# Where the experts' weights start in on-chip memory: 320 modulo 512 instead of a multiple of 512

**Profiler page.** How to read it: one execution, slowest core, us unless ns; L and a number is a source line. 1 busy time by engine, 2 the same in 40 slices (tenths; PEclk the granted TensorE clock), 3 DMA queues, 4 the chain that set the end, 5 groups by cost and what they waited for, 6 DMA issues and landing times. The chain is left out here.

```text
span 920.2 us, 22781 instructions
## 1 busy us (share of the span) xinstructions
PE 903.5 (98%) x6982; PEld 815.6 (89%) x6983; DVE 694.1 (75%) x1816; ACT 367.3 (40%) x605; POOL 403.9 (44%) x486
## 2 busy tenths in 40 slices
PE   8999999999999999999999999999999999999996
PEld 7798988889898989888898989898888999999996
DVE  6878777787868687777878696877676777777773
ACT  5654544353545445443525454453432222222220
POOL 3654342443425243424434243434242666555554
PEclk9999999999999999999999999999999999999999
DMA  6432413132322324141323223241156888888870
GB/s 216 136 116 70 125 51 120 69 103 90 93 100 93 116 69 125 46 125 69 103 80 103 91 92 126 69 125 47 59 204 144 145 143 143 148 137 135 137 128 1
DMA packets 141992, 98.63 MB, mean 107 GB/s; under 512 B 53136, under 2 KB 133008, under 8 KB 141968
## 3 DMA queue, kind: packets, MB, share of 16 engines
q1 hardware_dynamic: 103584, 62.50, 23.7%
q0 software_dynamic: 15920, 25.32, 12.5%
q10 hardware_dynamic: 22464, 10.51, 4.8%
HBM read 53.29 MB, written 46.43 MB: 108 GB/s over the span
## 5 line engine op out<-in xcount | busy, mean ns | idle before, releaser
L350 PE MATMUL bank<-wexp_hi,xnT_hi 128*128 (+1 forms) x560 | 188.1, 336 | 1.5 <-DVE xnT_lo L1149 1.1
L352 PE MATMUL bank<-wexp_hi,xnT_lo 128*128 (+1 forms) x560 | 185.7, 332 | 0.0
L351 PE MATMUL bank<-wexp_lo,xnT_hi 128*128 (+1 forms) x560 | 185.7, 332 | 0.0
L1227 POOL TENSOR_TENSOR h_lo<-gated,h_hi 128x256 fp32r<-128x256 f32 x128 | 98.7, 792 | 141.2 <-ACT h_hi L709 141.2
L350 PEld LDWEIGHTS bank<-wexp_hi,xnT_hi 128*128 128x128 f32 x560 | 106.3, 190 | 15.1 <-issue 4.6
L352 PEld LDWEIGHTS bank<-wexp_hi,xnT_lo 128*128 128x128 f32 x560 | 106.4, 190 | 10.3
L351 PEld LDWEIGHTS bank<-wexp_lo,xnT_hi 128*128 128x128 f32 x560 | 106.4, 190 | 9.5
L350 PE MATMUL bank<-xnT_hi,win_hi 128*128 128x512 f32 x256 | 102.1, 399 | 0.0
L351 PE MATMUL bank<-xnT_lo,win_hi 128*128 128x512 f32 x256 | 100.4, 392 | 0.0
L352 PE MATMUL bank<-xnT_hi,win_lo 128*128 128x512 f32 x256 | 99.6, 389 | 0.0
L1251 POOL TENSOR_TENSOR res<-res,bo_t 128x256 f32<-128x256 f32 x64 | 49.2, 801 | 112.3 <-DMA res<-x 112.3
(11 more groups left out here) (198 smaller groups left out, 2377.4 us busy)
## 6 DMA issues: line engine op xcount, KB each, us to landing
res<-x SPq DMA_DIRECT2D x16, 512.0 KB, 3.6
out<-res SPq DMA_DIRECT2D x16, 512.0 KB, 2.8
xt<-x SPq DMA_DIRECT2D x15, 512.0 KB, 3.4
xn_d<-xt SPq DMA_DIRECT2D x15, 512.0 KB, 4.9
xt<-xn_d SPq DMA_DIRECT2D x60, 128.0 KB, 2.7
xt<-h_d SPq DMA_DIRECT2D x76, 64.0 KB
xt<-h_d ACTq DMA_DIRECT2D x76, 64.0 KB
kb<-h_d SPq DMA_DIRECT2D x76, 64.0 KB
```

Source lines behind the costliest of these rows:

```text
L350: e.matmul(to, w_hi, m_hi_, start=first_, stop=False, skip_group_check=free)
L351: e.matmul(to, w_hi, m_lo_, start=False, stop=False, skip_group_check=free)
L352: return e.matmul(to, w_lo, m_hi_, start=False, stop=last_, skip_group_check=free)
L1227: ins = pool.tensor_tensor(h_lo[:, j, cols], gated[:, j % 2, cols], h_hi[:, j, cols].bitcast(f32), ALU.subtract)
```

**Starting point.**

| what | value |
|---|---|
| time, median of 3 runs | 922.63 us |
| the profiled execution: its own time | 922.05 us |
| its span in the profile | 920.2 us |
| TensorE matmuls busy (PE) | 903.5 us, 98% |
| TensorE weight loads (PEld) | 815.6 us, 89% |
| VectorE (DVE) | 694.1 us, 75% |
| GpSimd (POOL) | 403.9 us, 44% |
| ScalarE (ACT) | 367.3 us, 40% |
| mean granted TensorE clock | 0.996 of full speed |

**Computes.**

```python
q, k = elu(xn @ Wq + bq) + 1, elu(xn @ Wk + bk) + 1
attn = (q @ (k.T @ v)) / max(q . sum(k), 1e-6) @ Wo + bo   # 16 heads of 16
shared = swiglu(xn @ w_in.T) @ w_out.T
# route: the best of 2 groups, in it the best 2 of 4 experts, weights w_se
h = swiglu(xn @ w1.T)
routed = sum over e of (h * w_se[:, e]) @ w2[e].T
out = x + attn + shared + routed
```

**Change tried.** The experts' weights are declared first, after a margin of 192 bytes, and so begin at 128 + 192 = 320 bytes. Each half is 40960 bytes, 80 x 512, so both halves begin at 320 modulo 512. A second gap of 192 bytes follows, after which all other buffers begin at the offset modulo 512 that they had; their absolute addresses move up, those of the buffers that used to stand ahead of wexp by 81920 bytes. No instruction, wait or transfer is added or taken away.

```diff
         KL = D + 10
-        LINE = 512
-        CONSTS = 128
-        sb("margin", [P, (LINE - CONSTS) // 4], f32)
+        SHIFT = 192
+        sb("margin", [P, SHIFT // 4], f32)
+        wexp_hi, wexp_lo = pair("wexp", [P, W1 + B * UNIT])
+        sb("aside", [P, SHIFT // 4], f32)
         wv_hi, wv_lo = pair("wv", [P, DC, D])
         wq_hi, wq_lo = pair("wq", [P, DC, D])
         win_hi, win_lo = pair("win", [P, DC, 1024])
         wout_hi, wout_lo = pair("wout", [P, HC, D])
-        wexp_hi, wexp_lo = pair("wexp", [P, W1 + B * UNIT])
         wo = sb("wo", [P, DC, D], f32)
```

**Forecast.** The prediction took TensorE to bound the kernel where the change acts. Its sum was 922.6 us plus nothing, with a small lean to faster (2.3 us if wexp saved 0.9 ns each); it predicted 922.2 us, range 915.5 to 927.5 us.

**Outcome.** Run time stayed within half a per cent, down by 0.34%.

The changed kernel took 919.03 us (median of 6 runs, 918.85 to 920.05) against 922.77 us of the kernel before beside it: a ratio of 0.9966, 95% interval 0.9956 to 0.9976. It is faster by 0.34%, and the interval leaves out the 0.2% that the prediction drew as its line.

A forecast was written before the change was run, and what follows sets the result against it.

The forecast's parts named there:

- the 0.2% that the prediction drew as its line: Whole kernel: chances were 0.33 for faster by over 0.2%, 0.45 for within 0.2%, 0.22 for slower.
- TensorE bounds the kernel: Second stage: matmuls busy for all 50 us of the stretch, wexp's waiting about 1 us in all, so start distances reach the end.
- The sum: Whole kernel: 922.6 us plus nothing, since the wk matmuls' offset cost nothing; a small lean to faster.
- lean to faster: Matmuls against wexp: if each saved wk's 0.9 ns, 2568 of them give 2.3 us, making 920.3 us.
- all 2568 matmuls against the experts' weights move alike: 1800 matmuls of 256 columns and 768 of 512: 1 ns each is 2.6 us, or 0.28%.
- the wk matmuls, at multiples of 128 bytes, show such starts to cost nothing: Six wk matmuls of 266 columns took 123.3 ns each against 124.2 ns expected; the offset may have saved 0.9 ns.
- a larger part of the 13 ns between two streams could go: Between 256-column streams, 120 ns apart against 106.7 ns streaming: more could go if equal load and stream offsets cause it; unsized.
- The strongest way to slower: wexp reads: three 512-byte lines per 1024-byte piece, or the 64-byte half-step, holding 2 ns a matmul: 5.1 us, 927.8 us.

**Why the prediction was right in its range, and wrong in its size.**

The main cause of the measured gain: the experts' weights, which stream through TensorE as the moving operand, no longer start at the same offset modulo 128 as the 128x128 stationary operand. With the two starts a multiple of 128 bytes apart (0 and 256 were tried), the 256-column matmuls against these weights follow each other every 120.0 ns; 320 or 64 bytes apart, every 117.4 to 117.8 ns. There are 1800 of them in the second stage, where TensorE hardly ever waits, and that stage's matmuls fell from 217.34 to 212.40 us. With the weights at 320 but all other buffers at 320 too, the matmuls were 120.0 ns apart again and the kernel took 922.12 us: no gain. With the weights at 320 in their old place, and the others on multiples of 512, the stage took 213.81 us and the kernel 919.26 us. That the partner is the stationary operand, and no other buffer, is argued and not shown by a run of its own.

Point by point:

- That TensorE bounds the kernel and a change of the distance between starts goes to the end: right. The distances between starts, summed by group, changed by -4.94 us (256-column matmuls), +1.93 (512-column), -1.29 (wk and wv) and +1.12 (all others), together the span's 3.2 us. The third comes from an early stretch at half clock (1.2 GHz) in the trace of the kernel before and not in that of the changed one, and the fourth is probably its counterpart, waits that were shorter behind it. The rows that the prediction used show waits of 0.2 + 1.3 + 0.1 = 1.6 us and not about 1; this changes nothing.
- The sum, nothing, with 0.9 ns saved by each matmul as a lean to faster: this is the step that failed. The prediction took 922.2 us as likeliest and gave its highest chance, 0.45, to a change within 0.2%; the kernel became 0.34% faster, 919.03 us. The 1800 short matmuls gained 2.7 ns each (4.94 us over 1800), three times the 0.9 ns it had weighed. The time lies in the range of 915.5 to 927.5 us because the range is wide: its lower end, 7 us below the kernel before, was worked out from no term.
- That all 2568 matmuls against the experts' weights move alike, 2.6 us for each ns: wrong. The 768 of 512 columns in the first stage lost 2.5 ns each (1.93 us over 768; 2.2 ns without the waits among them). With their part of the weights, w1, alone put back to a multiple of 512, they took 176.39 us, as before the change (176.41). The loss took back two fifths of the gain.
- That the wk matmuls, at multiples of 128 bytes, show such starts to cost nothing: borne out for the experts' weights, with nothing gained either, by the weights at 256 (921.39 against 921.75 us). But the 0.9 ns that wk seemed to save was no price for an offset: the wv matmuls right behind, whose starts are all at distance 0, took 0.71 us for six, 118 ns each and not 120. In the kernel before, from the first wv matmul to the next wk matmul:

```profile
396.29 0.28 PE L350 MATMUL bank<-wv_hi,xnT_hi 128*128 128x256 f32 x1
...
397.00 0.29 PE L350 MATMUL bank<-wk_hi,xnT_hi 128*128 128x266 f32 x1
```

- That a larger part of the 13 ns between two streams could go if it comes from the weight load and the moving stream starting at the same offset: the mechanism that the runs point to, named with no size and left out of the sum. The weight loads from h fell from 192 to 188 ns only beside the stream of the experts' weights and stayed at 192 ns beside that of wout; 2.6 of the 13 ns went.
- The strongest way to slower, a 1024-byte piece in three 512-byte lines instead of two: did not happen. Its 927.8 us lay outside the prediction's own range. The kernel with all buffers at 320 touches as many lines as the changed one, yet its matmuls in the second stage are 120.0 ns apart, as before the change.

How the two reads hinder each other inside the memory is not shown; the runs show only that the distance decides. The Trainium skill, "TensorE: Matmul & The Clock Gate", section "Step-by-step: what each phase is for", says that TensorE has two independent read ports into SBUF, one for the streaming operand and one for the stationary one. By that rule the distance of the two starts would not matter; the run with everything at 320 shows that it does, and the measurement decides. The same page, section "Back-to-back issue gap", gives N / 2.4 + 2.5 ns for an isolated gap, by which an estimate for 256 columns is 109 ns. These streams of a weight load and a matmul took 120.0 and 117.4 ns: the changed kernel is nearer to it, and still some 8 ns away.

**What to carry to other kernels.**

Where TensorE does not wait and every matmul brings a weight load, the starts of the moving and the stationary buffer are a parameter like any other: try them 64 bytes apart modulo 128 for 256-column matmuls, and leave them at the same offset for 512-column ones, where the same step cost 2.2 to 2.5 ns each. Both numbers are from one kernel, so measure them anew. Set the offset for each use of a buffer, since one buffer here held operands of both kinds, and look at the distance between starts by group, not only at the total. A group that is a few ns off a sum says little until a neighbour group without the property has been read beside it. Before a difference between two traces is put down to the layout, compare the granted clock of the same stretch in both.

**What the runs showed of the hardware that was not expected.**

- The sign turns with the width of the stream: at a distance of 320, 2.7 ns gained at 256 columns, 2.5 ns lost at 512, where the weight loads stayed at 188 ns. Why is open.
- The distance of the starts is not the whole rule. The wv matmuls, of 256 columns and at distance 0, took 118.3 to 118.4 ns in all eight kernels and not 120.0, between wk matmuls of 266 columns. Why is open.
- Single executions hold a stretch in which the granted clock is 0.50, the level of 1.2 GHz, though TensorE does not wait in it. In three traces (before, 320 at the old place, w1 put back) it lies between 11 and 16 us and adds 1.3 to 1.5 us to wk and wv; in the one with every buffer at 320 it lies at 695 us and adds 1.4 us, after 5 us of which TensorE was busy for 3.0 (for 3.7 to 4.4 in the other seven). The other four traces have none between 8 and 900 us. The mean granted clock differs as much among the six executions of the changed kernel alone (0.995 to 0.998), so the layout need have no part in it.
